# Long-convolution attention and quantised FFN: skip term from the diagonal of the pair products, and a written-out order for every engine

## The edit

The skip term is taken from the pair products themselves: GpSimd multiplies the diagonal of `kv` (head i with itself) by the skip factors, VectorE sums over the 8 heads and multiplies by the context, and the result enters `mix_bank` as a ninth slice, in the place that `xt` had. x is added from `x_all` when VectorE reads `mix_bank`. The loads of `c_all`, `xt` and `blocks` are gone, and so are the block matmul, the scaling of the block matrix and `vc`. The epsilons of the norms ride as an extra column in the sums of squares. The shared `step` and the loop are gone: each engine has its order written out call by call, with a semaphore for each unit or half. Clipping of the weights moves from VectorE to GpSimd, bias scaling from VectorE to ScalarE, the first tile's pairs from GpSimd to VectorE; four Toeplitz buffers replace two, and the hidden rows have two buffers. TensorE's filler matmuls in the drain are gone, those at the start are 10 and 4 where there were 5 and 3. `BY_DMA = 0` leaves all hidden rows to be transposed by TensorE.

```diff
-            def mask_context(t, u):
-                pool.tensor_tensor(vc[:, u, :], v[:, u, :], row(c_all, t),
-                                   ALU.mult).then_inc(vc_ready, 1)
+            def skip_pairs(t):
+                for half in range(HALVES):
+                    wait_pairs(pool, t, half)
+                wait(pool, skip_summed, t - 1)
+                own = kv[:, t % 2, :]
+                own = bass.AP(own.tensor, own.offset, [
+                    own.ap[0], [PAIRS, HALVES], [NH, B], [B * NH + 1, NH]])
+                pool.tensor_tensor(
+                    skipped[:, t % 2, :, :, :], own,
+                    skip_rep[:, t * NH:(t + 1) * NH].unsqueeze(1).unsqueeze(1)
+                    .broadcast_to([P, HALVES, B, NH]), ALU.mult).then_inc(skipped_ready, 1)
...
+            def sum_skipped(t):
+                dve.wait_ge(skipped_ready, t + 1)
+                wait(dve, term_ready, t)
+                dve.tensor_reduce(skip_sums, skipped[:, t % 2, :, :, :], AX.X, ALU.add)\
+                    .then_inc(skip_summed, 1)
             def skip_term(t):
-                sums = y_c[:, 0:L] if at(t, TILES - 1) else mix_bank[:, L:2 * L]
-                dve.tensor_tensor(term[:, :], sums, row(c_all, t), ALU.mult)\
-                   .then_inc(term_ready, 1)
+                dve.wait_ge(skip_summed, t + 1)
+                wait(dve, mix_in_psum, t)
+                c = row(ct_all, t).rearrange("p (m b j) -> p m b j", m=HALVES, j=NH)
+                dve.tensor_tensor(term[:, :, :, :], c, skip_sums.unsqueeze(3)
+                                  .broadcast_to([P, HALVES, B, NH]), ALU.mult)\
+                    .then_inc(term_ready, 1)
...
-                dve.scalar_tensor_tensor(x2[:, u, :], mix_bank[:, 0:L], 1.0, term[:, :],
+                dve.scalar_tensor_tensor(x2[:, t % 2, :], mix_bank[:, 0:L], 1.0, row(x_all, t),
                                          ALU.mult, ALU.add, accum_out=total2[:, :])\
...
-            def eps2(t):
-                dve.tensor_scalar(ve2[:, :], var2[:, :], LN_EPS, float(L * L), ALU.add, ALU.mult)\
-                   .then_inc(var2_ready, 1)
...
-                pe.wait_ge(skip_ready, t + 1)
-                pe.wait_ge(vc_ready, t + 1)
                 wait(pe, x2_ready, t)
-                pe.matmul(mix_bank[:, L:2 * L], skipsum[:, u, :], vc[:, u, :],
-                          start=True, stop=True)
-                pe.wait_ge(xt_in[u], 16 * (g + 1))
-                pe.wait_ge(sum4_done, 2 * t + 2)
+                pe.wait_ge(term_ready, t + 1)
                 for half in range(HALVES):
+                    pe.wait_ge(sum4_done[half], t + 1)
-                    pe.matmul(mix_bank[:, cols], xt[:, u, half * P:(half + 1) * P],
+                    pe.matmul(mix_bank[:, cols], term[:, half, :, :].rearrange("p b j -> p (b j)"),
                               ident[:, :], is_transpose=True, start=True, stop=False)
...
+            conv(8, 0)
+            conv(8, 1)
+            for t in range(7, 10):
+                mix(t)
+                gate_val(t - 2, 1)
+                project(t - 4)
+                conv(t + 1, 2)
+                transpose_xq(t - 1, t + 3)
+                conv(t + 1, 3)
+                gate_val(t - 1, 0)
+                transpose_v(t + 3, t)
+                conv(t + 2, 0)
+                conv(t + 2, 1)
+                transpose_hq(t - 3)
+            mix(10)
```

More of the change, by code:

```diff
@@ L249, in pipeline @@
[L249 to L261, removed]
@@ new lines, in _ @@
+            load_toep(9)
+            store(0)
+            load_toep(10)
+            load_x(6)
+            load_context(6)
+            store(1)
+            store(2)
+            load_toep(11)
+            store(3)
+            load_toep(12)
+            load_x(7)
+            load_context(7)
+            store(4)
+            load_toep(13)
+            store(5)
+            load_toep(14)
+            store(6)
+            load_toep(15)
+            store(7)
+            store(8)
+            store(9)
@@ L330, in _ @@
+            store(10)
+            store(11)
+            store(12)
+            store(13)
+            store(14)
+            store(15)
             for u in range(2):
@@ new lines, in _ @@
+            rstd1_of(0)
+            rstd1_of(1)
+            rstd1_of(2)
+            pairs(1, 0)
+            pairs(1, 1)
+            skip_pairs(0)
+            skip_pairs(1)
+            clip_weights(GATE)
+            rstd1_of(3)
+            clip_weights(VAL)
+            pairs(2, 0)
+            pairs(2, 1)
+            pairs(3, 1)
+            pairs(3, 0)
+            rstd2_of(0)
+            skip_pairs(2)
+            fold(2, 0)
+            fold(2, 1)
+            rstd1_of(4)
+            skip_pairs(3)
@@ new lines, in _ @@
+            add_out_bias(0)
+            add_out_bias(1)
+            rstd2_of(1)
+            rstd1_of(5)
+            clip_weights(OUT)
+            fold(3, 0)
+            rstd2_of(2)
+            rstd1_of(6)
+            fold(3, 1)
+            pairs(4, 0)
+            pairs(4, 1)
+            rstd1_of(7)
+            skip_pairs(4)
+            pairs(5, 0)
+            pairs(5, 1)
+            rstd2_of(3)
+            rstd1_of(8)
+            fold(4, 0)
+            fold(4, 1)
+            skip_pairs(5)
@@ new lines, in _ @@
+            add_out_bias(2)
+            for t in range(3, 7):
+                add_out_bias(t)
+                pairs(t + 3, 0)
+                pairs(t + 3, 1)
+                rstd1_of(t + 6)
+                fold(t + 2, 0)
+                fold(t + 2, 1)
+                rstd2_of(t + 1)
+                skip_pairs(t + 3)
+            add_out_bias(7)
+            pairs(10, 0)
+            pairs(10, 1)
+            fold(9, 0)
+            fold(9, 1)
+            rstd2_of(8)
+            skip_pairs(10)
@@ new lines, in _ @@
+            add_out_bias(8)
+            pairs(11, 0)
+            rstd1_of(13)
+            pairs(11, 1)
+            fold(10, 0)
+            fold(10, 1)
+            rstd2_of(9)
+            skip_pairs(11)
+            add_out_bias(9)
+            pairs(12, 0)
+            pairs(12, 1)
+            fold(11, 0)
+            fold(11, 1)
+            rstd2_of(10)
+            skip_pairs(12)
+            pairs(13, 1)
+            add_out_bias(10)
+            rstd1_of(14)
+            pairs(13, 0)
@@ new lines, in _ @@
+            fold(12, 0)
+            fold(12, 1)
+            rstd2_of(11)
+            add_out_bias(11)
+            skip_pairs(13)
+            pairs(14, 0)
+            rstd2_of(12)
+            rstd1_of(15)
+            add_out_bias(12)
+            fold(13, 0)
+            pairs(14, 1)
+            fold(13, 1)
+            pairs(15, 0)
+            pairs(15, 1)
+            skip_pairs(14)
+            fold(14, 0)
+            rstd2_of(13)
+            skip_pairs(15)
+            fold(14, 1)
@@ new lines, in _ @@
+            normalise1(1)
+            mean_of(2)
+            centre1(2)
+            square1(2)
+            evacuate_vT(0)
+            mean_of(3)
+            evacuate_vT(1)
+            abs_sum(VAL)
+            normalise1(2)
+            centre1(3)
+            square1(3)
+            round_weights(GATE)
+            round_weights(VAL)
+            evacuate_vT(2)
+            abs_sum(OUT)
+            normalise1(3)
+            scale_bias(GATE)
+            scale_bias(VAL)
+            ternary(VAL)
@@ new lines, in _ @@
+            evacuate_vT(3)
+            ternary(GATE)
+            centre2(0)
+            round_weights(OUT)
+            square2(0)
+            dequant_scales(0)
+            mean_of(4)
+            seed_gate(0, 0)
+            centre1(4)
+            quantise_x(0)
+            square1(4)
+            centre2(1)
+            mean_of(5)
+            normalise1(4)
+            evacuate_xqT(0)
+            centre1(5)
+            square2(1)
+            square1(5)
+            silu(0, 0)
+            mean_of(6)
@@ new lines, in _ @@
+            seed_gate(0, 1)
+            normalise1(5)
+            centre2(2)
+            square2(2)
+            centre1(6)
+            quantise_x(1)
+            square1(6)
+            dequant_scales(1)
+            silu(0, 1)
+            mean_of(7)
+            evacuate_vT(4)
+            seed_gate(1, 0)
+            evacuate_xqT(1)
+            normalise1(6)
+            quantise_x(2)
+            centre1(7)
+            silu(1, 0)
+            square1(7)
+            seed_gate(1, 1)
+            mean_of(8)
@@ new lines, in _ @@
+            evacuate_vT(5)
+            normalise1(7)
+            silu(1, 1)
+            quantise_hidden(0)
+            evacuate_xqT(2)
+            seed_gate(2, 0)
+            centre1(8)
+            centre2(3)
+            square1(8)
+            square2(3)
+            dequant_scales(2)
+            silu(2, 0)
+            seed_gate(2, 1)
+            ternary(OUT)
+            mean_of(9)
+            quantise_x(3)
+            silu(2, 1)
+            evacuate_vT(6)
+            seed_gate(3, 0)
```

(485 more changed lines are left out.)

1344 lines of the change are left out of this document (634 added, 710 removed).

## The computation

```python
# block 1; v = layernorm(x), x1 = x2 = context, all (16, 128, 256)
kv = vr[:, :, :, None, :] * x2r[:, :, None, :, :]       # 8 x 8 pairs of heads
y = causal_convolution(kv, k)                           # by FFT, one filter of length 256 per tile
y = y + kv * skip                                       # skip: one number per channel i
out = einsum('bhijl,bhil->bhjl', y, x1r)                # times context i, summed over i
x = x + out
# block 2
x = x + bit_linear(silu(bit_linear(xn, gate_w, gate_b)) * bit_linear(xn, val_w, val_b), out_w, out_b)
# with xn = layernorm(x); bit_linear: rows quantised to 8 bits by their own maximum,
# weights to -1, 0, 1 by the mean of their absolute values; 256 -> 1024 -> 256
```

## Baseline

| | before |
|---|---|
| time, median of 3 runs (lowest to highest) | 201.95 us (201.75 to 202.99) |
| profiled execution: time, span | 202.5 us, 200.7 us |
| mean granted TensorE clock | 0.98 |
| TensorE busy | 179.7 us (90%) |
| VectorE busy | 167.1 us (83%) |
| ScalarE busy | 154.5 us (77%) |
| GpSimd busy | 150.6 us (75%) |
| DMA moved | 17.24 MB |

### One profiled run, no edit

The page is one execution under the profiler, slowest core; times in us unless marked ns, Lnnn a source line. Parts: engine busy times, 40 slices in busy tenths (PEclk is TensorE's granted clock), DMA queues, the critical chain, the costliest instruction groups (busy, mean ns, idle before and its releaser), DMA issues.

```text
span 200.7 us, 3805 instructions
## 1 busy us (share of the span) xinstructions
PE 179.7 (90%) x914; PEld 106.7 (53%) x914; DVE 167.1 (83%) x368; ACT 154.5 (77%) x329; POOL 150.6 (75%) x150
## 2 busy tenths in 40 slices
PE   1887676899879999999999999999999999999773
PEld 1743422636346565646565656565656565667462
DVE  0078999489999898899889988998989898988972
ACT  4558778489989797888889887979795848498631
POOL 0479978498689898979898989898989696342220
PEclk9999996699999999999999999999999999999998
DMA  5999625000006110431033102410111010000001
GB/s 169 270 411 397 196 78 180 3 26 28 26 28 200 38 54 26 139 101 52 28 106 129 52 26 82 153 52 26 53 29 55 27 52 0 29 0 28 0 30 55
DMA packets 11537, 17.24 MB, mean 86 GB/s; under 512 B 1408, under 2 KB 7936, under 8 KB 11008
## 3 DMA queue, kind: packets, MB, share of 16 engines
q1 hardware_dynamic: 11520, 17.05, 25.8%
HBM read 14.95 MB, written 2.10 MB: 85 GB/s over the span
## 4 chain that ended last, share of the span: by engine, by line
PE 39%; POOL 21%; issue 18%; DVE 7%; ACT 6%; DMA 5%; SPq 2%; POOLq 1%; DVEq 0%; ACTq 0%
POOL kv L350 9%; PE y_a L927 5%; PE y_b L927 5%; DMA w_raw<-in_vw 5%; POOL sum L363 4%; PE o_bank L1037 4%; PE mix_bank L961 3%; PE v_bank L1018 3%; PE g_bank L1018 3%; PE y_a L925 3%; PE y_c L927 3%; POOL x_all L377 3%; POOL rstd L343 3%; DVE bias_rep L793 2%; DVE w_clip L784 2%
## 5 line engine op out<-in xcount | busy, mean ns | idle before, releaser
L350 POOL TENSOR_TENSOR kv<-vT,ct_all 128x1024 f32<-128x1024 f32 x32 | 69.4, 2170 | 1.9 <-ACT vT L485 1.9
L363 POOL TENSOR_TENSOR sum<-prod 128x512 f32<-128x512 f32 x29 | 36.9, 1274 | 12.4 <-DVE prod L645 12.3
L455 ACT ACTIVATE silu_g<-g_bank,scales 128x512 f32<-128x512 f32 x30 | 20.5, 683 | 12.8 <-PE v_bank L1018 12.8
L927 PE MATMUL y_a<-kv,toep 128*128 128x512 f32 x48 | 25.2, 606 | 3.2 <-DVE prod L645 2.3
L343 POOL TENSOR_TENSOR rstd<-ve,minus_half 128x1 f32<-128x1 f32 x32 | 17.7, 552 | 12.3 <-DVE ve L683 11.0
L927 PE MATMUL y_b<-kv,toep 128*128 128x512 f32 x48 | 26.0, 624 | 0.7 <-DVE prod L645 0.7
L719 DVE TENSOR_SCALAR v_bank<-bias_rep,inv_x 128x512 f32<-128x512 f32 x30 | 22.6, 754 | 1.2 <-DVE hid L726 0.2
L726 DVE TENSOR_TENSOR hid<-v_bank,silu_g 128x512 f32<-128x512 f32 x30 | 20.5, 683 | 2.8 <-ACT silu_g L455 2.7
L472 ACT ACTIVATE g_bank<-bias_rep,inv_x 128x512 f32<-128x512 f32 x30 | 20.5, 684 | 0.6 <-ACT silu_g L455 0.2
L731 DVE TENSOR_REDUCE hmax<-hid 128x1 f32<-128x1024 f32 x16 | 19.4, 1210 | 0.0
L1018 PE MATMUL v_bank<-w_t,xqT 128*128 128x512 bf16 x60 | 18.3, 388 | 0.9 <-DVE v_bank L719 0.9
(11 more groups left out here) (130 smaller groups left out, 389.8 us busy)
## 6 DMA issues: line engine op xcount, KB each, us to landing
x_all<-in_x SPq DMA_DIRECT2D x8, 256.0 KB, 3.0
toep<-in_toep SPq DMA_DIRECT2D x16, 128.0 KB, 2.1
ct_all<-in_ct SPq DMA_DIRECT2D x8, 256.0 KB, 3.2
c_all<-in_c SPq DMA_DIRECT2D x8, 256.0 KB, 3.5
xt<-in_xt SPq DMA_DIRECT2D x16, 128.0 KB, 2.2
out<-res SPq DMA_DIRECT2D x16, 128.0 KB, 1.8
w_raw<-in_gw SPq DMA_DIRECT2D x1, 1024.0 KB, 7.3
w_raw<-in_vw SPq DMA_DIRECT2D x1, 1024.0 KB, 9.4
```

What stands on the lines that cost most here:

```text
L350: pool.tensor_tensor(o.rearrange("p (i b j) -> p i b j", i=NH, j=NH), vT[:, u, half * P:(half + 1) * P].rearrange("p (b i) -> p i b", i=NH ...
L363: pool.tensor_tensor(sum4[:, u, half * UNIT:(half + 1) * UNIT], src[:, 0:UNIT], src[:, UNIT:], ALU.add).then_inc(sum4_done, 1)
L455: act.activation(silu_g[:, half * UNIT:(half + 1) * UNIT], bank_[:, :], ACT.Silu, scale=scales[:, u, 0:1]).then_inc(silu_done, 1)
L927: pe.matmul(bank_[:, :], toep[:, u, 0:P], k[:, half, cols], start=(half == 0), stop=True).then_inc(y_ready, 1)
```

## A guess before measuring

TensorE was taken to bound the stretch from 57.77 to 180 us, with VectorE close behind. 201.95 us less 4 us there and 3.5 us ahead of it, drain unchanged, gave 194.5 us, between 189 and 200 us.

## On the chip

The edit cost 5.4% of the run time.

| | before | after |
|---|---|---|
| time, median (lowest to highest) | 201.85 us (201.50 to 202.99) | 213.23 us (212.84 to 213.67) |
| ratio after/before, 95% interval | | 1.054 (1.050 to 1.057) |
| profiled execution: time, span | 202.5 us, 200.7 us | 213.31 us, 211.5 us |
| mean granted TensorE clock | 0.98 | 0.944 |
| busy: TensorE, VectorE | 179.7, 167.1 us | 176.9, 162.1 us |

A forecast was written before the change was run, and what follows sets the result against it.

The forecast's parts named there:

- The skip term leaves TensorE: Middle, 57.77 to 180 us, twelve tiles: without the block matmul TensorE's tile falls from 10.2 to about 9.75 us; 4 us counted.
- the discount: Middle: only three quarters of the 0.43 us a tile counted, 0.32 us, since TensorE and VectorE run within 0.2 us.
- The start gains 3.5 us: Before 57.77 us: TensorE slack filled by earlier convolution, VectorE relieved of clipping and bias scaling; 3.5 us from about 4.7 idle.
- The rival of the prediction: VectorE and GpSimd miss each other, TensorE waits 0.5 us more a tile, drain clock falls; near 205 us; slower: 0.06.

## Looking back

### Why the prediction was wrong

The forecast was 194.5 us, between 189 and 200 us; the change measured 213.23 us against 201.85 before. The main cause is one move: the three clips of the weights (maximum and minimum over 128x2048) went from VectorE, where they took 1.8 to 3.2 us each, to GpSimd, where each takes 7.07 us. With the clips back on VectorE and nothing else changed, the kernel took 197.01 us, 16.2 us less than the change. With only the clips moved, the kernel before rose from 202.53 to 221.93 us.

- **The skip term leaves TensorE: right.** The forecast took the block matmul's 0.43 us a tile from TensorE's 10.2 us, expected 9.75 us, and then counted only three quarters of the gain over twelve tiles, 4 us, because VectorE would be nearly as full (9.55 us a tile). The tile went from 10.12 to 9.69 us (measured between residuals, the VectorE instructions that add x to the mixed result, from tile 8 to 11 of the changed kernel), which is the whole 0.43 us. A matmul of the same size put back in tiles 0 to 14 cost 0.47 us a tile in the middle and 6.0 us in all. So the discount was not needed: VectorE's new reduction took 418 ns, as sized, but VectorE was busy for 9.0 us a tile and not 9.55. Why its busy time fell from 9.3 us in spite of the reduction was not taken apart. What the matmul costs outside the middle is not shown either: twelve tiles at 0.47 us already make 5.7 of the 6.0 us.
- **The start gains 3.5 us: wrong, and the step that failed.** The prediction said "VectorE gives up clipping and bias scaling" and counted only the relief. It put the clip at nothing on the engine that took it over. The profile before had no GpSimd instruction with maximum and minimum; its one `tensor_scalar` there multiplies and adds 1024 elements in 1.12 us, and by that a clip would be 2.2 us. With the pair replaced by multiply and add, the same instruction took 1.90 us and the kernel 196.60 us; with maximum and minimum it took 7.07 us and the kernel 213.23 us. The gain was missing even without the slow clips: with them on VectorE and a matmul of the block's size put back, the kernel took 203.03 us against 202.53 before, so order, relief and all else together gave nothing.
- **GpSimd was on the path at the start.** It was busy for only 75% of the span, but the chain of waits of the kernel before runs mostly through it from 30 to 43 us: reciprocal roots, a fold, pair products. TensorE was busy for 7.51 of 10 us from 30 to 40 us. Four pieces of that chain (start us, us, what):

```profile
30.56 0.55 POOL rstd L343
31.11 1.23 POOL sum L363
...
35.17 2.08 POOL kv L350
...
40.76 2.09 POOL kv L350
```

- **How 21.2 us of clips reached the end.** Two of them sat in front of the pairs of tile 2, which started at 39.35 us; with the clips on VectorE they start at 27.38. TensorE idled 4.92 us for those pairs. The third clip sat in front of a 0.56 us reciprocal root, for which VectorE waited 5.4 us and TensorE, behind VectorE, 4.2 us. And two folds on VectorE, which read both inputs from SBUF, took 4.96 and 4.91 us instead of 0.69 while a clip ran. TensorE idled 4.35 us behind the first of them. The Trainium skill, "SBUF — State Buffer", section "Who interferes with whom", says that a VectorE instruction with two SBUF inputs contends with a GpSimd instruction that reads SBUF. The trace agrees: products with one input in PSUM kept to 0.68 us in the same stretch. The same section of the Trainium skill has the loser fully blocked for the whole instruction of the other engine, but it says so of VectorE's two-port modes and not of such a fold. Here the fold that started at 24.27 us ended at 29.23, and the clip at 31.28, so by this trace the hold ended at least 2 us before the clip did; a fold that started at 30.99 us, in the last 0.3 us of the clip, took its usual 0.69 us.
- **The clock followed the holes.** The granted clock was 0.83 and 0.66 in the windows from 30 to 50 us and 0.74 from 60 to 80 us, the stretches in which TensorE had idled; a pair of matmuls of 1.02 us took 2.04 us after each hole. How much of the 16.2 us this is, no run shows. With the clips on VectorE, TensorE was full from 60 to 80 us, at 0.99, but that profiled execution had low stretches elsewhere (0.74 up to 20 us, 0.84 from 40 to 60 us), and its mean clock of 0.948 was hardly above the 0.944 of the changed kernel.
- **The rival of the prediction was right in one small part.** It had VectorE and GpSimd missing each other in the middle, and the clock falling in the drain for want of fillers, at 205 us. The middle shows nothing of it: TensorE is busy for 70.00 of 70.00 us from 110 to 180 us. The clock in the drain did fall, to 0.85 from 200 us on against 0.92 in the last window before; the last two projections took 1.92 and 1.42 us where they had taken 1.05 us each. That is about 1.2 us. That the missing fillers are the reason was not tried.
- **The rest of the change is worth nothing that these runs show.** With the clips on VectorE and the matmul put back, 203.03 us against 202.53 before is a ratio of 1.003 (1.000 to 1.006). The written orders, the spared loads, the extra Toeplitz buffers and the dropped epsilon steps add up to nothing, within about 1 us. Which of them help and which cost was not taken apart.

How the 16.2 us divide between GpSimd's own queue, the blocked folds and the half clock stays open; the runs removed them together.

### What to carry to other kernels

When work moves between engines, price it on the engine that receives it, by a row with the same operations and not only the same shape; where the profile has none, the forecast is open by the largest ratio known between operations of that engine (here 3.7). Then look at what stands behind it in that engine's queue, and at the chain of waits in the stretch where the work will land: an engine that is idle for a quarter of the span can still be the one that makes the next tile's input, as GpSimd was here at the start. A saving on TensorE, full for the whole middle, came back here at its full price, tile by tile; the next engine was busy for 9.0 us of a tile of 9.69 us.

### What the runs showed of the hardware that was not expected

- On GpSimd, `tensor_scalar` over 128x2048 float32 took 7.07 us with maximum and minimum, and 1.90 us with multiply and add, in place in both cases; with another output buffer the clip still had a median of 7.08 us. The Trainium skill, "GPSIMD Engine Reference", section "4.1 Engine selection", calls instructions with one input roughly line-rate there. Multiply and add agrees (0.93 ns an element, where a VectorE reduction over 128x2048 took 2.29 us or 1.12 ns an element), maximum and minimum does not (3.45 ns).
- A VectorE fold of 128x512 from SBUF went from 0.69 to 4.96 us beside such a clip, and to 2.25 us beside the 1.90 us of multiply and add. Beside the pair products of GpSimd such folds took between 1.15 and 2.20 us.
